# Four fused graph layers: the mask of the third layer's head scores is added by VectorE instead of TensorE

**Profiler page.** How to read it: one execution, slowest core, us unless ns; L and a number is a source line. 1 busy time by engine, 2 the same in 40 slices (tenths; PEclk the granted TensorE clock), 3 DMA queues, 4 the chain that set the end, 5 groups by cost and what they waited for, 6 DMA issues and landing times.

```text
span 1421.7 us, 32325 instructions
## 1 busy us (share of the span) xinstructions
PE 1371.7 (96%) x11584; PEld 1225.1 (86%) x11653; DVE 1136.5 (80%) x2732; ACT 1012.5 (71%) x3245; POOL 355.7 (25%) x684
## 2 busy tenths in 40 slices
PE   8999999999989998999999999999999999999996
PEld 7888888888869996889889888988898889888984
DVE  5788888776769886678888888888888888888775
ACT  4778888888865555767777777777777777777643
POOL 2122222211226662212121221221212212212111
PEclk9999999999999999999999999999999999999999
DMA  7600000000000000000000000000000000000000
GB/s 252 173 8 2 2 2 2 2 2 2 2 1 2 1 1 1 1 2 9 9 9 16 9 9 16 9 16 9 8 16 9 9 16 9 16 9 9 16 16 23
DMA packets 23999, 25.67 MB, mean 18 GB/s; under 512 B 1952, under 2 KB 23200, under 8 KB 23712
## 3 DMA queue, kind: packets, MB, share of 16 engines
q1 hardware_dynamic: 23120, 23.54, 5.2%
q10 hardware_dynamic: 720, 0.07, 0.0%
HBM read 15.21 MB, written 8.39 MB: 17 GB/s over the span
## 4 chain that ended last, share of the span: by engine, by line
PE 77%; ACT 14%; issue 4%; DVE 3%; POOL 1%; ACTq 0%; POOLq 0%; DVEq 0%
PE bank L1560 10%; PE bank L1532 7%; PE bank L1463 6%; PE bank L1346 6%; PE bank L1545 4%; PE bank L1369 4%; PE bank L1447 4%; PE bank L1316 4%; PE bank L1633 3%; PE bank L1592 3%; PE bank L1354 3%; PE bank L1434 2%; PE bank L1425 2%; ACT probs L1181 2%; PE bank L1650 2%
## 5 line engine op out<-in xcount | busy, mean ns | idle before, releaser
L1013 ACT ACTIVATE probs<-bank,negtop 128x128 f32<-128x128 f32 x512 | 185.6, 413 | 48.5 <-DVE negtop L718 48.5
L1560 PE MATMUL bank<-wout_hi,headsT_hi 128*128 128x258 f32 x512 | 153.3, 299 | 0.0
L1560 PE MATMUL bank<-wout_lo,headsT_hi 128*128 128x258 f32 x512 | 144.7, 283 | 0.0
L1560 PE MATMUL bank<-wout_hi,headsT_lo 128*128 128x258 f32 x512 | 144.6, 282 | 0.0
L1545 PE MATMUL bank<-probsT,whs 128*128 128x128 f32 x1024 | 136.2, 276 | 0.2 <-ACT probsT L1189 0.2
L309 POOL TENSOR_TENSOR var_eps<-mv,eps_tile 128x2 f32<-128x2 f32 x96 | 35.0, 365 | 404.8 <-DVE mv L295 404.8
L1013 ACT ACTIVATION_READ_ACCUMULATOR probs<-bank,negtop 128x1 f32 x512 | 129.2, 252 | 0.0
L1545 PEld LDWEIGHTS bank<-probsT,whs 128*128 128x128 f32 x1024 | 124.3, 192 | 0.9 <-ACT probsT L1189 0.4
L793 DVE TENSOR_TENSOR headsT_lo<-em,headsT_hi 128x512 fp32r<-128x512 f32 x128 | 110.9, 866 | 6.7 <-ACT headsT_hi L1169 5.5
L536 POOL TENSOR_TENSOR var_y<-mv_y,eps_tile 128x2 f32<-128x2 f32 x32 | 6.8, 211 | 433.1 <-DVE mv_y L917 433.1
L1532 PE MATMUL bank<-wh_hi,hT_hi 128*128 128x512 f32 x256 | 107.2, 419 | 4.1 <-ACT whs L1155 2.0
(11 more groups left out here) (247 smaller groups left out, 4551.9 us busy)
## 6 DMA issues: line engine op xcount, KB each, us to landing
x_all<-in_x SPq DMA_DIRECT2D x32, 256.0 KB, 2.9
out_x<-x_all SPq DMA_DIRECT2D x32, 256.0 KB, 2.1
wh<-in_L_gnn_W_heads SPq DMA_DIRECT2D x2, 512.0 KB, 9.6
a_heads<-in_L_gnn_a_heads SPq DMA_DIRECT2D x1, 1024.0 KB, 12.5
wout<-in_L_gnn_W_out SPq DMA_DIRECT2D x1, 1024.0 KB, 11.6
raw<-in_L_gnn_W SPq DMA_DIRECT2D x1, 512.0 KB, 4.1
ffn<-in_L_gnn_w SPq DMA_DIRECT2D x2, 256.0 KB, 7.4
probsT<-in_L_gnn_Wq SPq DMA_DIRECT2D x1, 256.0 KB, 3.6
```

The source lines that it names most:

```text
L1013: last = nc.scalar.activation(probs[:, r, i, :], bank[4 + r][:, i * N:(i + 1) * N], ACT.Exp, bias=negtop0[:, r, i:i + 1], scale=float(DH) ...
L1560: last = nc.tensor.matmul(bank[5 + c][:, 0:D + 2], src[:, i, o, c, :], w[:, k, :], start=(k == 0 and src is headsT_hi and w is wout_hi), s ...
```

**Starting point.**

| what | value |
|---|---|
| time, median of 3 runs | 1422.06 us (1419.46 to 1422.16) |
| profiled execution: its time, its span | 1423.5 us, 1421.7 us |
| TensorE busy, share of the span | 1371.7 us, 96% |
| VectorE busy | 1136.5 us, 80% |
| ScalarE busy | 1012.5 us, 71% |
| GpSimd busy | 355.7 us, 25% |
| 950 to 1200 us, within the third stage: TensorE, VectorE, ScalarE busy | 246.15, 213.45, 185.03 us of 250 |
| granted TensorE clock there | 1.00 |
| chain that ended last: TensorE, ScalarE, VectorE | 77%, 14%, 3% |
| identity-and-mask matmuls of the change: first and last start | 551.3 and 1327.3 us, 379 ns each |

**Computes.**

```python
def _gat_heads(x, adj, W, a):
    O = W.shape[-1]
    Wh = jnp.einsum('bnf,hfo->bhno', x, W)
    f1 = jnp.einsum('bhno,ho->bhn', Wh, a[:, :O])
    f2 = jnp.einsum('bhno,ho->bhn', Wh, a[:, O:])
    e = f1[:, :, :, None] + f2[:, :, None, :]
    e = jnp.where(e > 0, e, LEAKY_ALPHA * e)            # 0.01
    e = jnp.where(adj[None, None] > 0, e, NEG_INF)
    attn = jax.nn.softmax(e, axis=-1)
    return jnp.einsum('bhnm,bhmo->bhno', attn, Wh)
...
h = jax.nn.elu(_gat_heads(enc_inputs, adj, W_heads, a_heads))     # 4 heads of 256
h = jnp.transpose(h, (0, 2, 1, 3)).reshape(B, N, -1)
out = jax.nn.elu(_gat_heads(h, adj, W_out[None], a_out[None])[:, 0])
ffn = jnp.maximum(out @ w1 + b1, 0.0) @ w2 + b2
y = ffn + out
# layer norm of y, then the residual; the fourth layer follows
```

**Modification.** VectorE adds the mask to the copied scores in place, with a new semaphore between the addition and the maximum. TensorE's two identity matmuls of a step are left out, and the score matmuls start the accumulation themselves. The leaky ReLU now acts on the scores without the mask. The mask tile is the same one, bfloat16; the scores are float32.

```diff
+        masked2 = sem("masked2")
...
                 def soft(c):
                     dve.wait_ge(scores2, g * 2 + c + 1)
+                    nc.vector.tensor_tensor(probs[:, c], probs[:, c], hide2[:, :, :], ALU.add).then_inc(masked2, 1)
+                    dve.wait_ge(masked2, g * 2 + c + 1)
                     nc.vector.tensor_reduce(negtop2[:, c, :], probs[:, c], AX.X, ALU.max, negate=True).then_inc(soft2, 1)
...
                     for c in range(G):
-                        nc.tensor.matmul(bank[1 + c][:, :], ident_bf[:, :], hide2[:, :, :], start=True, stop=False)
-                    for c in range(G):
                         rows = slice(c * 32, (c + 1) * 32)
                         nc.tensor.matmul(bank[1 + c][:, :], left[rows, :], right[rows].rearrange("p h n -> p (h n)"),
-                                         start=False, stop=True).then_inc(s2_full, 1)
+                                         start=True, stop=True).then_inc(s2_full, 1)
```

**Effect.** The kernel needs nearly the same time, 0.18% more.

The changed kernel takes 1424.51 us (median of 19 runs, 1423.51 to 1426.57) against 1422.26 us for the kernel before in the same rounds: a ratio of 1.0018, with a 95% interval of 1.0012 to 1.0025. It is slower, by about 2 us. The profiled execution took 1425.5 us, its span is 1423.7 us, 2.0 us more than before.

A forecast was written before the change was run, and what follows sets the result against it. The prediction took the chain returning to TensorE as the bound, not its busy share: of 14 us spared, most becomes waiting and some 2 us stay in the first steps, giving 1420 us, range 1410 to 1434.

The forecast's parts named there:

- steady steps as long as before: Third stage: TensorE's 0.43 us saved per step mostly turns into a longer wait at the matmul behind ScalarE's copy.
- some 2 us gained in the first ones: First steps of the third stage, lacking the fourth layer, keep TensorE's 0.43 us each, some 2 us.
- Where the chain returns to TensorE: Third stage: VectorE's third ELU, ScalarE's cast and copy, then TensorE's matmul, which already waits 0.16 us for the copy.
- The price of an addition: VectorE's two 128x512 additions per step: 0.72 us each with the semaphore wait, 1.44 us per step.
- what the clash with GpSimd gives back: VectorE's subtraction beside GpSimd's addition: overlap shrinks by about 0.7 us, leaving VectorE some 0.75 us late.
- 0.6 us of slack at the cast: Before ScalarE's cast: third ELU ends about 0.5 us later, after its 0.25 us idle time, using up 0.6 us slack.
- The forecast's rival: Overlap stays, VectorE 1.44 us late, cast about 0.55 us later in some 27 steps: 1437 us; chance of slower 0.32.
- TensorE's gain: Two mask matmuls left out of each third-stage step: TensorE spared about 0.43 us per step, 14 us in all.

**Why the prediction was wrong.**

The forecast was 1420 us: steady steps as long as before, and some 2 us gained in the first ones. Measured were 1424.51 us against 1422.26.

**The main cause.** The two additions lengthen VectorE's run from the feed-forward sum to the ELU of the third of the four heads by 1.46 us in every step of the third stage, only 0.37 us of that came back from a clash with GpSimd, and TensorE waits for what follows from that ELU. A steady step grew from 25.87 to 26.01 us. Leaving out TensorE's two matmuls is worth 0.54 us of a step: with no mask at all a step took 25.33 us and the kernel 1404.54 us. But with the additions added to the old kernel and the matmuls kept, a step took the same 26.02 us (1426.4 us in all). So VectorE's chain sets the step, and what TensorE saves is spent waiting.

**Where the chain returns to TensorE.** The prediction named this place: third ELU, ScalarE's cast, ScalarE's copy, TensorE's matmul. That was right. In the changed kernel the cast waits 0.18 us for the ELU and the matmul begins 15.95 us into the step instead of 15.29, of which 0.54 us are only the earlier start of the scores. Moving this ELU ahead of a normalisation in VectorE's order, with no work taken away, gave a step of 25.71 us and 1415.5 us: that one late result cost 0.30 us of each step.

**The price of an addition.** Forecast 0.72 us each with its semaphore, measured 0.72 and 0.74 us. That was right; the forecast took it from a multiplication of the same shape.

**The step that failed: what the clash with GpSimd gives back.** A subtraction on VectorE took 1.58 us instead of 0.65 to 0.69 us, because GpSimd's 128x512 addition of the beta row ran beside it. The prediction held that GpSimd would move later by one addition and VectorE by two, so that 0.7 us of the overlap would go. The subtraction fell to 1.21 us only, 0.37 us. GpSimd had moved by about 1.1 us, not 0.72 (its addition began 5.58 us into the step instead of 3.96, less the 0.54 us by which the scores start earlier), because its first small operation was itself held up by VectorE's second addition: the addition ran from 1021.23 to 1021.89, and GpSimd's 128x2 operation began at 1021.39 and took 0.55 us. It is 0.20 us long before the change and in the kernel without a mask, and 0.55 us when the additions alone are put into the old kernel. So VectorE was 1.46 - 0.37 = 1.09 us late where I had 0.75. Behind the 0.25 us of idle time that the ELU had ahead of it, the forecast left 0.5 us of lateness, which 0.6 us of slack at the cast would have covered. Measured, the ELU ended 0.71 us late (14.97 us into the step instead of 13.72, less 0.54), 0.1 us more than the slack, and that agrees with the growth of the step, 0.14 us. The forecast's rival, that nothing at all comes back from the clash and the time is 1437 us, was off the other way. With GpSimd's addition cut to two columns of each graph the subtraction took 0.69 us, a step 25.48 us, and the kernel 1410.24 us. This fits what the Trainium skill says in "SBUF — State Buffer", section "SBUF: two separate sides": an operation of VectorE with two SBUF inputs and one of GpSimd that reads SBUF exclude one another on a shared port pair, and the one that comes second is blocked until the other is done. The trace nearly agrees: the subtraction, which began second, ended 0.56 us after GpSimd's addition both before the change (1022.99 and 1022.43) and after it (1024.52 and 1023.96), somewhat less than the 0.65 to 0.69 us that it takes alone.

**TensorE's gain.** I had 0.43 us, from the start of the two score matmuls to that of the product behind them; the pair left out was worth 0.54 us. The row was a poor model: in the trace the two score matmuls start 0.003 us apart, so their 0.43 us are not the time of two that follow one another. In the first steps, which lack the fourth layer, a gain of 1.4 us stayed where some 2 us were forecast. The steady steps then lost 3.3 us (from 1.4 us ahead to 1.9 us behind, behind TensorE's wait), and the emptying pipeline 0.1 us.

**What I had not seen.** The maximum of the fourth layer's scores lies on the same VectorE chain, and ScalarE came to wait 0.26 us for it. In the changed kernel this is hidden behind the later ELU; once the ELU is early, it alone keeps a step 0.38 us above the 25.33 us that a step takes without any mask. (The maximum was not moved forward alone.) With both results moved forward in VectorE's order a step took 25.33 us, as without any mask, and the kernel 1409.65 us. So the additions cost a steady step nothing but the lateness of these two results; VectorE's longer busy time by itself cost none. What this second move costs at the end of the kernel (97.8 us from the last scores to the end, against 93.8 us with the ELU alone moved and 94.1 us without a mask) was not pursued.

**What to carry to other kernels.**

When work moves from the busiest engine to one with idle time, ask which result of the second engine comes late and who is next to wait for it; compare that lateness with the slack at that very place, a few tenths of a us here, not with the idle share. When a sum leans on a clash that will shrink, move both sides of it: the new operation may hold up the other engine as well, and the clash then moves along. If only the order within an engine makes a result late, try to do it earlier before counting the cost of the work: here that turned a loss of 0.14 us a step into a gain of 0.54 us.

**What the hardware showed that I had not expected.**

VectorE's addition of two SBUF tiles holds up GpSimd, and not only the other way round: a 128x2 operation went from 0.20 to 0.55 us beside it and ended at 1021.94, 0.05 us after the addition. VectorE's maximum, with one input, took 0.69 us beside GpSimd's 0.69 us power operation, as long as the step's first maximum, which had no GpSimd operation beside it. A bfloat16 mask made the addition no dearer: 0.66 to 0.69 us, against 0.69 us for the multiplication of two float32 operands.
